# Four of sixteen blocks of a normalised activation turned by DMA transposes instead of TensorE and ScalarE

### What does this kernel compute?

```python
x = x + layernorm(attn(layernorm(x)))
x = x + layernorm(ffn(layernorm(x)))

# attn(z)
q, k, v = split(z @ w_qkv)               # 2048 x 2048 each, 16 heads of 128
q, k = rope(q), rope(k)
q, k = layernorm(q, scale, bias), layernorm(k, scale, bias)      # per head
a = tril((q @ k.T) ** 4)
out = ((a / a.sum(-1)) @ v) @ w_out
# ffn(z): z @ binarize(weight).T + bias
```

### What was edited?

Blocks 9, 11, 13 and 15 are no longer turned by TensorE and copied by ScalarE. SyncE issues one DMA transpose for each, from LNC to the block's place in LNXT: that of block 9 ahead of the last load of x, the others behind it. Whoever waited for a block's evacuation or for its reading out of LNC now waits for the semaphore d_xt when the block is one of the four. The transposes wait for each other in turn.

```diff
+BY_DMA = (9, 11, 13, 15)
+
+
+def nth_turned(m):
+
+    return sum(1 for k in range(m) if (k in BY_DMA) == (m in BY_DMA))
...
+        d_xt = sem("d_xt")
...
+        def block_turned(m):
+
+            if m in BY_DMA:
+                return d_xt, 16 * (nth_turned(m) + 1)
+            return xev, 2 * (nth_turned(m) + 1)
+
+        def block_left(m):
+
+            if m in BY_DMA:
+                return d_xt, 16 * (nth_turned(m) + 1)
+            return xtr, 2 * (nth_turned(m) + 1)
...
# TensorE
-                    w.wait_ge(xev, 2 * (m + 1))
+                    w.wait_ge(*block_turned(m))
...
-                if 0 <= m < MC:
+                if 0 <= m < MC and m not in BY_DMA:
                     w.wait_ge(lnc, m + 1)
                     for half in range(2):
-                        w.wait_ge(xev, 2 * (m - 1) + half + 1)
+                        w.wait_ge(xev, 2 * (nth_turned(m) - 1) + half + 1)
...
# VectorE
-            w.wait_ge(xtr, 32)
+            w.wait_ge(xtr, 2 * (MC - len(BY_DMA)))
+            w.wait_ge(d_xt, 16 * len(BY_DMA))
...
# ScalarE
-                if 2 <= k < MC + 2:
+                if 2 <= k < MC + 2 and k - 2 not in BY_DMA:
                     for half in range(2):
-                        w.wait_ge(xtr, 2 * (k - 2) + half + 1)
+                        w.wait_ge(xtr, 2 * nth_turned(k - 2) + half + 1)
...
-                    w.wait_ge(xtr, 2 * (m - 1))
+                    if m >= 2:
+                        w.wait_ge(*block_left(m - 2))
...
# SyncE
+            def turn_block(m):
+                w.wait_ge(lnc, m + 1)
+                w.wait_ge(d_xt, 16 * nth_turned(m))
+                y.dma_start_transpose(
+                    AP(LNXT, m * E, [[KC * N, 128], [128, 16], [1, 128]]),
+                    LNC[:, (m % 2) * E:(m % 2 + 1) * E]).then_inc(d_xt, 16)
+
             for c in range(MC):
                 w.wait_ge(lnc, c - 4)
                 y.dma_start(out=XIN[c % 5], in_=xh[c * 128:(c + 1) * 128, :]
                             ).then_inc(d_x[c % 5], 16)
+                if c == MC - 2:
+                    turn_block(9)
+            for m in BY_DMA[1:]:
+                turn_block(m)
```

### Where does the old version spend its time?

The page is one execution under the profiler, slowest core; times in us unless marked ns, Lnnn a source line. Parts: engine busy times, 40 slices in busy tenths (PEclk is TensorE's granted clock), DMA queues, the critical chain, the costliest instruction groups (busy, mean ns, idle before and its releaser), DMA issues.

```text
span 1519.4 us, 31652 instructions; the slowest of 8 cores (1512.8 to 1519.4 us)
## 1 busy us (share of the span) xinstructions
PE 1408.8 (93%) x9256; PEld 809.9 (53%) x9256; DVE 1173.5 (77%) x3196; ACT 790.1 (52%) x1642; POOL 182.5 (12%) x374
## 2 busy tenths in 40 slices
PE   2779999999999999999999999867999999999996
PEld 1455566666666666566666666544444444444442
DVE  4978788888888878878888888765577777777777
ACT  3860677767767777777777777677000100101001
POOL 1000111211211111102112112212100000000000
PEclk9999999999999999999999999978999999999998
DMA  9644333623614624434335237955843243342222
GB/s 250 226 98 75 68 60 66 114 50 71 119 36 85 109 46 85 82 66 91 65 68 107 53 67 124 147 93 150 262 109 111 96 140 98 111 138 84 97 56 83
DMA packets 181734, 154.14 MB, mean 101 GB/s; under 512 B 164384, under 2 KB 164384, under 8 KB 173376
## 3 DMA queue, kind: packets, MB, share of 16 engines
q0 software_dynamic: 15840, 89.73, 24.9%
q1 hardware_dynamic: 165728, 62.40, 19.1%
HBM read 132.19 MB, written 29.36 MB: 106 GB/s over the span
## 4 chain that ended last, share of the span: by engine, by line
PE 54%; DVE 26%; issue 8%; DMA 6%; ACT 3%; SPq 1%; DVEq 1%; POOL 0%; ACTq 0%; POOLq 0%
PE P L405 22%; PE P L497 13%; PE P L511 12%; PE P L456 4%; PE P L439 4%; DVE QN L625 3%; DMA KFM<-QN 3%; DVE T L542 3%; DVE QR L552 3%; DVE QST L559 2%; DVE T L545 2%; DMA AFM<-xb 2%; DVE OUTH L656 2%; DVE XST L576 2%; DVE XB L667 1%
## 5 line engine op out<-in xcount | busy, mean ns | idle before, releaser
L405 PE MATMUL P<-WH,LNXT 128*128 128x384 bf16 x4096 | 758.3, 327 | 14.2 <-ACT VPAD L759 10.5
L405 PEld LDWEIGHTS P<-WH,LNXT 128*128 128x128 bf16 x4096 | 394.9, 98 | 276.1 <-issue 30.2
L797 ACT ACTIVATE XB<-P 128x512 bf16<-128x512 f32 (+3 forms) x640 | 330.5, 521 | 13.9 <-PE P L439 11.2
L802 ACT ACTIVATE S4B<-XB 128x512 bf16<-128x512 bf16 (+3 forms) x379 | 219.5, 579 | 54.6 <-ACT XB L797 1.7
L439 PE MATMUL P<-QFM,KFM 128*128 128x512 bf16 (+3 forms) x640 | 225.9, 358 | 7.5 <-DVE KFM L637 4.5
L511 PE MATMUL P<-SW,L2F 128*128 128x512 fp8e4 x1024 | 223.3, 379 | 0.8 <-DMA L2F<-LN2C 0.8
L497 PE MATMUL P<-LNXT,WH 128*128 128x512 bf16 x1024 | 223.3, 379 | 0.1
L511 PEld LDWEIGHTS P<-SW,L2F 128*128 128x128 bf16 x1024 | 100.0, 98 | 122.0 <-issue 1.2
L497 PEld LDWEIGHTS P<-LNXT,WH 128*128 128x128 bf16 x1024 | 100.2, 98 | 120.7 <-issue 0.2
L848 POOL TENSOR_TENSOR S4B<-S4B,TRI 128x128 bf16<-128x128 bf16 x160 | 76.3, 478 | 703.4 <-ACT S4B L802 700.7
L542 DVE TENSOR_TENSOR T<-P,CS 128x256 f32<-128x256 f32 x256 | 106.5, 416 | 60.4 <-PE P L405 59.8
(11 more groups left out here) (100 smaller groups left out, 1089.4 us busy)
## 6 DMA issues: line engine op xcount, KB each, us to landing
WH<-wqkv POOLq DMA_DIRECT2D x16, 1536.0 KB, 13.5
X<-xb POOLq DMA_DIRECT2D x9, 1024.0 KB, 5.1
out<-X POOLq DMA_DIRECT2D x9, 1024.0 KB, 4.6
XB<-fwt POOLq DMA_DIRECT2D x16, 512.0 KB, 8.0
LNXT<-wout POOLq DMA_DIRECT2D x16, 512.0 KB, 13.0
attn_sc<-AFM SPq DMA_DIRECT2D x15, 512.0 KB, 16.2
XB<-xb SPq DMA_DIRECT2D x7, 1024.0 KB, 6.9
WH<-attn_sc POOLq DMA_DIRECT2D x13, 512.0 KB, 5.9
```

The source lines that it names most:

```text
L405: mm = t.matmul(PQ[m % 2][:, 0:384], LNXT[:, m * E + kc * 128:m * E + (kc + 1) * 128], WH[par][:, kc * 384:(kc + 1) * 384], start=(kc == 0 ...
L797: s.activation(S2B[u % 4][:, 0:nj], PS[u % 4][:, 0:nj], ACTF.Square).then_inc(s2, 1)
L802: s.activation(S4B[u % 8][:, 0:nj], S2B[u % 4][:, 0:nj], ACTF.Square).then_inc(s4, 1)
```

### How long did it take before?

| | before |
|---|---|
| time, median of 3 (us) | 1522.74 |
| time of the profiled execution (us) | 1520.92 |
| its span on the slowest core (us) | 1519.4 |
| PE, DVE, ACT busy, share of the span | 93%, 77%, 52% |
| 60 to 80 us: PE, DVE, ACT busy (us of 20) | 15.11, 18.42, 17.57 |
| 60 to 80 us: share of DMA busy, GB/s | 0.59, 220 |
| 120 to 140 us: PE, DVE, ACT busy (us of 20) | 19.79, 17.81, 1.94 |

### What was expected?

The prediction took VectorE to bound the first 107 us, with TensorE nearly full behind it; 1522.7 us plus 0.2 at the tail plus 1.5 for stalls gave about 1524.5 us, range 1518 to 1534 us.

### What happened to the run time?

The kernel now needs 1.9% more time.

| | before | after |
|---|---|---|
| time, median (us) | 1522.66 | 1552.42 |
| ratio, with its 95% interval | | 1.0191 [1.0175, 1.0207] |
| time of the profiled execution (us) | 1520.92 | 1547.49 |
| its slowest core: span (us) | 1519.4 (core 7) | 1545.7 (core 5) |
| its fastest core: span (us) | 1512.8 | 1517.9 |

The kernel took 29.8 us more (1552.42 us), where 1524.5 us was predicted. The cores, which run the same program, now differ by 28 us where they differed by 7. Which core is slowest changes: core 5 in the profiled execution, core 5 and core 2 in two others of 1551.8 and 1553.05 us. First the spans of the kernel after by core: span, mean granted clock.

A forecast was written before the change was run, and what follows sets the result against it.

The forecast's parts named there:

- VectorE bounds the stage, so freeing ScalarE buys nothing before 91.8 us: First 107 us, head 0's projection stage: VectorE busy 18.42 of 20 us, so removing ScalarE's evacuations gains nothing until 91.8 us.
- Block 15 normalised 2.0 us earlier: End of the stage: without block 13's two evacuations on ScalarE, block 15 is normalised at 98.7 instead of 100.74 us, -2.0 us.
- That gain given back by the transpose at the tail, +0.2 us in sum: Stage's tail: block 15's transpose lands at about 104.8 us, projection ends at 107.4 against 107.25 us; +0.2 us in sum.
- The transposes of blocks 9 and 11 landing after 9 to 10 us beside the loads, a stall of 0 to 2 us each: Blocks 9 and 11, beside loads of x and WH: stalls, perhaps one more for block 13, +1.5 us together.
- The slow case that I wrote down: Each transpose takes 15 us or more behind loads, stalling its buffer 8 us: +32 us, 1555 us; over 2% slower: 0.02.
- The shift reaches the end one to one: Behind the first stage TensorE is nearly full, so the stage's shift, +0.2 and +1.5 us, passes whole into the kernel's time.

### Why was the prediction wrong?

**The main cause.** The changed kernel lost 29.8 us (1552.42 against 1522.66 us, ratio 1.0191 [1.0175, 1.0207]) because one transpose, that of block 9, is issued right behind a 1 MB load of x and just ahead of the 1.5 MB load of head 1's weights, and then lands 12 to 31.5 us after its issue instead of 4.3 us. Block 11 is normalised into the half of LNC that this transpose reads; ScalarE waited 26.3 us for it on the slowest core, VectorE behind ScalarE, and TensorE 28.1 us for the block. With block 9 alone turned by DMA the kernel took 1551.91 us, all of the loss; with all four turned but the weights' load issued some 32 us earlier (42 instead of 74 us) it took 1524.69 us, ratio 1.0022.

**VectorE bounds the stage, so freeing ScalarE buys nothing before 91.8 us; borne out, but never tested by itself.** Where block 9's transpose was issued ahead of the load of x and landed in 4.9 us (core 0), the normalisations of blocks 10, 11 and 12 started 4.77 and 4.64 us apart, against 4.88 us before, and ahead of block 12 ScalarE waited 2.2 us for VectorE: it was free and had to wait.

**Block 15 normalised 2.0 us earlier; right.** With only blocks 13 and 15 turned by DMA, where no transpose took over 5.1 us, it came 1.8 us earlier on core 5, and 1.6 to 1.9 us on the eight cores, counted from the normalisation of block 9.

**That gain given back by the transpose at the tail, +0.2 us in sum; a little off.** I added 1.5 us for the queue to the 4.6 us of landing, but the landing is counted from the issue and holds that already: with only blocks 13 and 15 turned by DMA that of block 15 took 4.3 us. Head 0's last projection ended 0.9 us earlier on core 5, not 0.2 us later. The time of the kernel, 1522.80 us and ratio 1.0008 [0.9997, 1.0019], doesn't show it.

**The transposes of blocks 9 and 11 landing after 9 to 10 us beside the loads, a stall of 0 to 2 us each; this is the step that failed.** I took the transpose as bytes that share the engines, from one that had run with nothing beside it, and added a few us. Measured beside loads of x alone (the weights' load moved some 32 us ahead) it took 7.4 to 8.8 us and ScalarE waited up to 2.4 us; beside the weights alone (only block 13 turned by DMA, the weights' load 4.4 us ahead of it) 8.6 to 10.6 us and up to 4.9 us: with only one of them there, the estimate would have been near. Beside both, block 9's took 12.1 to 31.5 us, with waits of ScalarE of 5.9 to 26.3 us. The two delays don't add up to that: 4.3 us with up to 4.5 us for the load of x and up to 6.3 us for the weights is 15.1 us at most, and on four of the eight cores it took 19.7 us or more. For block 11 the estimate held: 4.3 to 9.4 us, as it went out only when block 9's had landed. The slow case that I wrote down (15 us or more, a stall of 8 us on each of four transposes, 1555 us) had the right kind of cause, but not the shape: it was one transpose, not four, so that its sum came near was luck.

**The clock after a stall, a term that was left out.** I priced a stall by its length alone. With only block 9 turned by DMA, the projection that followed it took 4.1 to 5.3 us on the eight cores, where it takes 2.76 us at the full clock: 1.4 to 2.5 us more on each.

**One core taken for eight; the second part of the miss.** I read the trace of one core and priced its stall. The kernel's time is that of the slowest core, and the delay differed from core to core, from 12.1 to 31.5 us. In the profiled execution the mean span of the cores rose by 12.0 us (1515.9 to 1527.9 us), the slowest by 26.3 us (1519.4 to 1545.7 us). More than half of that, 14.3 us, is the spread between cores. The delay falls on another core from one execution to the next, so the slowest of eight nearly always meets a long one. The mean's rise of 12.0 us alone is already a little over the 11.3 us that my range allowed (1534 against 1522.7 us).

**The shift reaches the end one to one; right.** On core 5 head 0's last projection came 24.7 us later (131.33 against 106.66 us) and the span was 27.6 us longer (1545.7 against 1518.1 us); on core 0 it was 13.4 and 11.8 us, and on core 7, where the two lie widest apart, 3.3 us later and 1.5 us shorter. The 2.9 us between on core 5 aren't traced; in 17 executions of the kernel before, of 1518.6 to 1524.9 us, the span of that core alone ran from 1511.0 to 1521.2 us.

**Two issuing engines, one set of DMA engines.** A transpose issued by SyncE with nothing but a load issued by GpSimd beside it landed after 8.6 to 10.6 us instead of 4.3. The Trainium skill, in "DMA: Bandwidth & Descriptors", section "Issuing engines are not separate DMA queues", says that transfers issued from SyncE, ScalarE and GpSimd all run on the same 16 DMA engines and interleave there. These times agree with it.

**Open.** Why the same meeting of transfers gives 12 us on one core and 31 us on another, and why the DMA engines were busy at nine tenths from 88 to 100 us on the slowest core while they moved mostly under 100 GB/s, wasn't found. On the two slowest cores the instruction that issues the transpose also took longest, 13.1 and 19.4 us; no run was made to find the cause of that. With block 9 alone it took 5.7 us on the core whose transpose landed last, after 25.6 us, so a long instruction doesn't explain the delay by itself.

### What carries over to other kernels?

Price a DMA transpose by what else is in flight when it goes out, not by one that ran alone: here 4.3 us became 7.4 to 10.6 beside one kind of transfer and 12 to 31.5 beside two. Where its source buffer is wanted again within two steps, put it where nothing large is in flight, or move the large load: one changed wait took the ratio from 1.0191 to 1.0022, though the moved load then held up loads of x by itself (ratio 1.0012 in the kernel before). And where the time is that of the slowest of eight cores, a wait whose length varies between cores costs about its worst case, not its mean: here 26.3 us on the slowest core, 12.0 us on the mean of eight.

### What did the runs show of the hardware?

- The instruction that issues a DMA transpose can hold its queue for long: 1.4 to 3.2 us with nothing large in flight, 1.6 to 1.9 us beside the weights alone, 5.3 to 6.7 us right behind a load of x, 12.5 to 15.2 us with two such loads and the weights in flight, 19.4 us at worst. A load that stood behind it on SyncE went out at 91.0 us on the slowest core, at 75.0 to 77.8 us on six of the others.
- The wait costs TensorE's clock as well. With block 9 alone turned by DMA, core 1's granted clock was 0.50, that is 1.2 of 2.4 GHz, from 80 to 90 us, where TensorE did nothing, and stayed there from 90 to 95 us, in which it ran the projection of block 9: 16 matmuls in 5.05 us, against 2.76 us for the next ones at 1.00. So 2.3 us come on top of this wait. A short wait cost as much elsewhere: with all four blocks turned and the weights loaded early, TensorE waited 2.3 us on core 1, and the next 16 matmuls took 5.3 us, at a granted clock of 0.63 from 80 to 85 us. The Trainium skill, in "TensorE: Matmul & The Clock Gate", section "Part 1: The HAM clock gate (the "warmup" mystery)", says that the throttled clock is the default and activity releases it. The traces agree: the clock of core 1 was at 0.50 after the idle stretch and back at 1.00 from 95 us, once it had run those 16 matmuls.
